# Second self-attention of a four-layer attention kernel: keys written by another queue, values projected later, fewer filler matmuls

## The chip, the cores and the metric

The kernel runs on one core of one Trainium2 chip. The metric is the device time in microseconds of one execution; the time before is the median of three runs. The profile is one execution of the program, recorded by the hardware's profiler.

## The reference, cut to what matters

Batch 2, 256 query tokens of width 128, a context of 512 tokens. Six attention layers in a row, with small layers between:

```
L0: SA0 self-attention (16 heads, distance bias), layernorm; CA0 cross-attention, layernorm, gated feed-forward, layernorm
L1: CA1 cross-attention (8 heads); u = layernorm(x) @ W_in.T @ Bmat
    scan over 256 tokens: s = silu(s @ A.T) + u_t;   x = x + states @ Cmat + mod
L2: SA2 self-attention: softmax(q k / 16) * triu, z reshaped without transposing the heads, layernorm
    CA2 cross-attention the same way, layernorm, feed-forward with relu, layernorm
L3: rmsnorm; CA3 cross-attention with a mask on keys; out @ Wo; rmsnorm(x + out)
```

## The kernel before, in words

**Units and groups.** A unit is one layer of one batch: units 0 and 1 are SA0, 2 and 3 CA0, 4 and 5 CA1, 6 and 7 SA2, 8 and 9 CA2, 10 and 11 CA3. The heads of a unit are taken in groups of four, numbered through the whole kernel: unit 6 has groups 20 to 23, unit 7 groups 24 to 27, unit 9 groups 32 to 35, unit 10 begins with group 36.

**A group's work.** `scores` (PE L842) writes a score tile into one of three PSUM banks (`ring`) and VectorE (DVE) reduces it to row maxima (L1278). When all tiles of the group are reduced, DVE writes the negative maxima as two bf16 parts (`shift_p`, L1286 and L1288). `shift` transposes them on PE and ScalarE (ACT) copies them into rows of `q_pack`: directly for the first group of most units and for group 21 (eight transposes L855, copy L1122), else through a small tile and a DMA by SP (two transposes L859, copy L1127, DMA L790). A `step` is one key tile of a group: four matmuls with keys as the stationary side into one of two exp banks (`st_ps`, L878), then one Exp by ACT (L1111). In SA2 GpSimd (POOL) multiplies the diagonal block with a triangle. `values` multiplies probabilities with values (L904 to L915); `drain` copies the sums out by ACT; `finish` transposes them on PE (L967) and DVE divides (L1297, L1300).

**Projections.** `kproj` and `qproj` are one f32 projection each (L1007); `vproj` is bias rows (L819) and one matmul per token tile (L1018), copied by ACT (L1199). Keys and queries are split into three bf16 parts (`ksplit`, `qsplit`; for SA2's keys DVE does it), and six DMAs each write them, row by row, into `k_odd` (`kload`, L777) and `q_pack` (`qload`, L738). All of these go through SP's queue, except unit 0's keys, which ACT's queue writes. The context of unit 10 is transposed on PE (`cT`, L995) and scaled by ACT (L1144).

**The scan.** 255 steps of a small matmul (L942) and a Silu (L1224), with a dense matmul between (L923). Behind it stand `ssm` (L1070, L1071), `xT` (L825), and the projections of units 6, 7 and 10.

**Dense matmuls.** `dense(n, steps)` issues n matmuls of 128x512 bf16 (L930) into an exp bank that is free, and nothing reads them. One stands behind every score tile of the first group of units 4, 5, 8 and 10 (`BETWEEN`), three behind that group's shift transposes, and 6, 10 and 24 while the queries of units 8 and 10 are written.

**The order.** All items are put in one list, `SCHED`, by `schedule()`. It takes the next item by the earliest start that it computes from `parts()` (the length of each item on each engine, written by hand) and `needs()` (which items stand before which). Each engine then goes through the list and does its own part of each item, in that order, waiting on semaphores. A line in `needs()` therefore both holds an item back and moves what the planner puts around it:

```
    def line(items, *first):
        before = list(first)
        for item in items:
            n.setdefault(item, []).extend(before)
            before = [item]
```

**Ends of units.** `tokd` (L1366, L1368) is DVE's scaling of a norm; for unit 8 its chain goes on with `stats` "c", `pow` on POOL, `norm` (L1357), transposes (`nT`, L825), XT by ACT (L1136), `qproj` of unit 10 and its `qload`. `zstore` and `zload` write and read SA2's and CA2's output through DRAM by SP.

Of the kernel before, what the change touches and what calls it, by code (L numbers as in the profile page):

```python
# [31 lines left out]
ACT = mybir.ActivationFunctionType  # L32
# [5 lines left out]
B, T, D = 2, 256, 128  # L38
# [7 lines left out]
TERMS = 6  # L46
Q_TERM = [0, 0, 0, 1, 1, 2]
K_TERM = [0, 1, 2, 0, 1, 0]
# [134 lines left out]
def parts(item):  # L183
# [6 lines left out]
    if kind == "values":  # L190
# [12 lines left out]
        "kproj": [("PE", 0.5 * wide), ("ACT", 0.4 * wide if wide == 1 else 1.2)], "ksplit": [("DVE", 1.5) if kind == "ksplit" and layer_of(item) in (SA0, SA2) else ("POOL", 1.3)], "krest": [("POOL", 1.3), ("ACT", 0.7)],  # L203
        "kload": [("ACT" if item == ("kload", 0) else "SP", 3.9), ("DMA", 2.2)],
        "vproj": [("PE", 0.6 * wide), ("ACT", 0.4 * wide)],
# [12 lines left out]
def needs():  # L218

    n = {}  # L220
# [6 lines that stand above are left out]
# [86 lines left out]
    for f in range(4):  # L313
        line([("glu", 3, f)], ("ffout", 2))
    line([("relu", 9)], ("ffout", 8))
    line([("win", 4)], ("ffout", 3))
    line([("win", 5)], ("uproj", 4))
# [6 lines left out]
    for b in range(B):  # L324
        line([("ssm", b), ("xT", b), ("qproj", 2 * SA2 + b), ("qsplit", 2 * SA2 + b), ("qload", 2 * SA2 + b)], ("scan",))
    line([("cnorm", 10)], ("scan",))
    return n

# [105 lines left out]

STEPS_AHEAD = {item: sum(i[0] == "step" for i in SCHED[:n]) for n, item in enumerate(SCHED) if item[0] in ("scores", "dense", "shift")}
IN_CHAIN = {"stats", "pow", "norm", "tokd", "zadd", "outmul"}
# [28 lines left out]
def build_program(nc, x_tok, x_t, ctx_tok, ctx_t, probs, mask, w, cols, rows, toks, ident, dist, slopes, tri, ones, out):  # L465
    with ExitStack() as stack:
        def sb(name, shape, dt=F32):
            return stack.enter_context(nc.sbuf_tensor(name, shape, dt))
# [61 lines left out]
        half = sb("half", [128, 8])  # L530
        q_scale = sb("q_scale", [128, 1])
        half_b = sb("half_b", [128, 4])
        cstats = sb("cstats", [128, 8, 6])
# [179 lines left out]
        def _(sp):  # L713
# [4 lines left out]
            for item in SCHED:  # L718
# [24 lines left out]
                elif item == ("kload", 1):  # L743
# [3 lines left out]
                    for part in range(PARTS):  # L747
# [4 lines left out]
                        for n in range(TERMS):  # L752
                            if K_TERM[n] == part:
                                sp.dma_start(k_term(1, n).rearrange("p (h t) -> p h t", t=T), kp[KSPLITS.index(1) % 2][:, part, 0:T]).then_inc(k_landed[1], 16)
                elif kind == "kload" and item != ("kload", 0):
                    u = item[1]
# [56 lines left out]
        def _(pe):  # L813
# [132 lines left out]
            for item in SCHED:  # L946
# [7 lines left out]
                elif kind == "shift":  # L954
                    shift(item[1])
                    if GROUPS[item[1]][1] == 0 and GROUPS[item[1]][0] in BETWEEN:
                        dense(3, STEPS_AHEAD[item])
                elif kind == "step":
# [136 lines left out]
        def _(act):  # L1095
# [7 lines left out]
            for item in SCHED:  # L1103
# [64 lines left out]
                elif item == ("kload", 0):  # L1168
# [3 lines left out]
                    for part in range(PARTS):  # L1172
                        if part < 2:
                            act.wait_ge(k_parts[0], part + 1)
                        else:
                            act.wait_ge(keys_split, KSPLITS.index(0) + 1)
                        for n in range(TERMS):
                            if K_TERM[n] == part:
                                act.dma_start(k_term(0, n).rearrange("p (h t) -> p h t", t=T), kp[KSPLITS.index(0) % 2][:, part, 0:T]).then_inc(k_landed[0], 16)
                elif kind == "krest":  # L1180
                    u = item[1]
# [37 lines left out]
                elif kind == "scan":  # L1219
                    act.wait_ge(scan_pre, 1)  # L1220
                    for t in range(1, T):
                        if t >= 2:
                            act.wait_ge(scan_h, t - 1)
                        nc.scalar.activation(G[:, t, :], scan_ps[:, (t - 1) * B:t * B], ACT.Silu).then_inc(scan_g, 1)  # L1224
                elif kind == "mod1":
                    src = filled(act, item)
# [425 lines left out]
```

## Time and profile before

| | |
|---|---|
| median of 3 runs | 627.26 us (621.99 to 707.47) |
| the profiled execution | 627.03 us |
| its span in the trace | 625.2 us |
| PE, DVE, ACT, POOL busy | 549.7, 308.9, 266.4, 123.8 us |
| mean granted clock of PE | 0.948 |

The span is what the trace shows between the first and the last instruction; the time has some 1.8 us around it. A busy PE is not PE at its peak: matmuls are pipelined and their ends are modelled. The chain follows the execution back from its last instruction, at each step to what released it.

### The profile page before, as it was taken

To read this page: it belongs to the slowest core of one execution; us is meant where nothing else is said; L and a number is where in the kernel's file an instruction comes from. 1 tells how busy PE (TensorE), PEld (TensorE's weight loads), DVE (VectorE), ACT (ScalarE), POOL (GpSimd) and SP (SyncE) were. 2 spreads that over 40 slices of the span, in tenths; PEclk is the share of its full clock that TensorE was granted. 3 is DMA by queue.
4 is the path that set the end of the run, shared out by engine and by line. 5 is a ranking of instruction groups with operands and counts; after the bars stand their busy time and mean duration, and the time that the engine had idled before them with its cause. 6 is when DMAs were issued, how large, how long until landed. Compare 5 with 4: busy or idle time off the path is not lost.

```text
span 625.2 us, 10448 instructions
## 1 busy us (share of the span) xinstructions
PE 549.7 (88%) x3946; PEld 287.8 (46%) x3946; DVE 308.9 (49%) x810; ACT 266.4 (43%) x578; POOL 123.8 (20%) x123
## 2 busy tenths in 40 slices
PE   4899888999988788999999999878888899799884
PEld 3665543346455243555555555544433334244332
DVE  4846488876267532000000000667577894577772
ACT  1246545564433353333333332255615557046553
POOL 9314500011020105910000000035711002010000
PEclk9999998999888988999999998679998999979997
DMA  5711310000220110000000000230140010200000
GB/s 152 290 52 41 79 53 25 2 2 2 77 51 0 43 35 0 2 1 0 1 2 1 0 1 0 78 79 3 18 86 22 15 19 1 43 1 21 7 11 10
DMA packets 41473, 20.78 MB, mean 33 GB/s; under 512 B 19462, under 2 KB 40511, under 8 KB 41280
## 3 DMA queue, kind: packets, MB, share of 16 engines
q1 hardware_dynamic: 38550, 15.42, 10.2%
q10 hardware_dynamic: 2872, 4.68, 2.1%
q8 instruction: 32, 0.52, 0.4%
q14 instruction: 19, 0.16, 0.1%
HBM read 6.54 MB, written 0.79 MB: 12 GB/s over the span
## 4 chain that ended last, share of the span: by engine, by line
PE 56%; DVE 22%; issue 6%; DMA 6%; ACT 5%; SPq 3%; POOL 1%; DVEq 0%; ACTq 0%; POOLq 0%
PE st_ps L923 13%; DVE rowmax L1278 13%; PE st_ps L942 8%; PE st_ps L878 6%; PE o_ps L915 5%; PE ring L842 5%; PE ring L1007 2%; PE ring L819 2%; SPq L738 2%; ACT probs_e L1111 2%; PE ring L1018 2%; DMA z_scratch<-attn 2%; DMA q_pack<-qp 2%; DVE shift_p L1286 1%; PE ring L967 1%
## 5 line engine op out<-in xcount | busy, mean ns | idle before, releaser
L1278 DVE TENSOR_REDUCE rowmax<-ring 128x1 f32<-128x512 f32 (+1 forms) x288 | 183.5, 683 | 37.0 <-PE ring L842 27.4
L1111 ACT ACTIVATE probs_e<-st_ps 128x1024 f32<-128x1024 f32 x144 | 144.7, 1024 | 93.9 <-PE st_ps L878 78.0
L923 PE MATMUL st_ps<-dist_sb,idb_sb 128*128 128x512 bf16 x268 | 104.4, 397 | 0.0
L1224 ACT ACTIVATE w_sb<-st_ps 64x2 f32<-64x2 f32 x255 | 42.1, 165 | 92.2 <-PE st_ps L942 92.1
L842 PE MATMUL ring<-k_odd,q_pack 96*128 96x256 bf16 (+1 forms) x224 | 64.0, 341 | 14.6 <-issue 4.8
L942 PEld LDWEIGHTS st_ps<-w_sb 64*64 64x64 f32 x508 | 47.7, 131 | 59.2 <-ACT w_sb L1224 59.2
L942 PE MATMUL st_ps<-w_sb 64*64 64x2 f32 x508 | 69.4, 204 | 0.4 <-ACT w_sb L1224 0.4
L1458 DVE TENSOR_TENSOR w_sb<-w_sb 64x512 f32<-64x512 f32 x1 | 0.7, 682 | 135.5 <-ACT w_sb L1224 135.5
L1497 POOL TENSOR_TENSOR rs<-ve,half 128x2 f32<-128x2 f32 x20 | 14.1, 704 | 263.7 <-DVE ve L1349 199.5
L878 PE MATMUL st_ps<-q_pack,k_odd 128*128 128x256 bf16 x320 | 54.8, 285 | 3.0 <-ACT probs_e L1111 2.2
L842 PE MATMUL ring<-k_even,q_pack 96*128 96x512 bf16 x128 | 46.4, 389 | 5.6 <-DVE rowmax L1278 3.6
L1514 POOL TENSOR_TENSOR kf<-kf,kp 128x512 f32<-128x512 f32 x8 | 9.3, 1158 | 176.4 <-ACT kf L1159 176.2
L842 PEld LDWEIGHTS ring<-k_odd,q_pack 96*128 96x128 bf16 x224 | 21.3, 103 | 46.0 <-DVE rowmax L1278 21.2
L915 PE MATMUL o_ps<-probs_e,v_even 128*16 128x256 f32 x512 | 41.6, 402 | 0.3
L878 PEld LDWEIGHTS st_ps<-q_pack,k_odd 128*128 128x128 bf16 x320 | 29.7, 101 | 24.9 <-issue 9.0
L1297 DVE RECIPROCAL rden<-ring 128x8 f32<-128x8 f32 x44 | 8.9, 203 | 61.9 <-PE ring L967 61.8
L878 PE MATMUL st_ps<-q_pack,k_even 128*128 128x256 bf16 x256 | 38.7, 277 | 0.5 <-ACT probs_e L1111 0.5
L878 PEld LDWEIGHTS st_ps<-q_pack,k_even 128*128 128x128 bf16 x256 | 22.1, 98 | 20.3 <-issue 11.0
L915 PE MATMUL o_ps<-probs_e,v_odd 128*16 128x256 f32 (+1 forms) x384 | 28.9, 385 | 0.6
L923 PEld LDWEIGHTS st_ps<-dist_sb,idb_sb 128*128 128x128 bf16 x268 | 26.0, 97 | 6.3 <-issue 2.0
L1122 ACT ACTIVATE q_pack<-ring 2x1024 bf16<-2x1024 bf16 x9 | 9.1, 1011 | 42.4 <-PE ring L855 42.4
L930 PE MATMUL st_ps<-dist_sb,idb_sb 128*128 128x512 bf16 x84 | 26.2, 402 | 0.0
(188 smaller groups left out, 662.3 us busy)
## 6 DMA issues: line engine op xcount, KB each, us to landing
q_pack<-qp SPq DMA_DIRECT2D x72, 64.0 KB, 2.0
k_even<-kp SPq DMA_DIRECT2D x24, 128.0 KB
k_odd<-kp SPq DMA_DIRECT2D x24, 128.0 KB, 2.4
w_sb<-in_w ACTq DMA_DIRECT2D x1, 2048.0 KB
k_odd<-kp SPq DMA_DIRECT2D x18, 64.0 KB
tok_sb<-in_toks ACTq DMA_DIRECT2D x1, 832.0 KB, 7.2
q_pack<-shift_t SPq DMA_DIRECT2D x35, 4.0 KB
ctxT_sb<-in_ctx_t SPq DMA_DIRECT2D x1, 512.0 KB, 6.3
```

What stands on the lines that cost most here:

```text
L738: sp.dma_start(q_term(u, n)[:, 0:HEADS[layer] * T].rearrange("p (h t) -> p h t", t=T), qp[b][:, Q_TERM[n], :]).then_inc(q_landed[u], 16)
L819: pe.matmul(dst[:, i * 128:(i + 1) * 128], ones_row[:, :], row_sb[:, ROW[name], :], start=(i == 0), stop=False, skip_group_check=True)
L842: last = nc.tensor.matmul(to, q_rows(u, 0, rows_n)[:, h * T + qt * 128:h * T + (qt + 1) * 128], k_rows(u, 0, rows_n)[:, h * n_keys:(h + 1) ...
L878: last = nc.tensor.matmul(to, k_rows(u, 0, rows_n)[:, h * n_keys + kt * 128:h * n_keys + (kt + 1) * 128], q_rows(u, 0, rows_n)[:, h * T:(h ...
L915: last = nc.tensor.matmul(o_ps[32 * j:32 * j + wide, 0:T], v[:, kt, heads_of(gi)[j], :], e[:, j * T:(j + 1) * T], start=(kt == 0), stop=(k ...
L923: nc.tensor.matmul(st_ps[1][:, 0:512], idb_sb[:, :], dist_sb[:, :, :].rearrange("p t k -> p (t k)"), start=True, stop=True)
L930: nc.tensor.matmul(st_ps[steps % 2][:, 0:512], idb_sb[:, :], dist_sb[:, :, :].rearrange("p t k -> p (t k)"), start=True, stop=True)
L942: nc.tensor.matmul(scan_ps[:, (t - 1) * B:t * B], W("at", S_STATE), G[:, t - 1, :], start=False, stop=(t == T - 1), skip_group_check=True) ...
L1111: nc.scalar.activation(probs_e[n % 3][:, :], st_ps[n % 2][:, :], ACT.Exp, scale=exp_scale(STEPS[n][0])).then_inc(exp_done, 1)
L1224: nc.scalar.activation(G[:, t, :], scan_ps[:, (t - 1) * B:t * B], ACT.Silu).then_inc(scan_g, 1)
L1278: nc.vector.tensor_reduce(rowmax[gi % 2][:, qt, j0:j0 + n], src[:, :].rearrange("p (h k) -> p h k", h=n), AX_X, ALU.max)\
L1497: nc.gpsimd.tensor_tensor(rs[b][:, :], ve[b][:, :], half[:, 0:QT], ALU.pow).then_inc(chain_s[b], 1)
```

## The change

Five things are done.

1. Unit 6's six key copies are issued by ACT's queue instead of SP's, where they stand in ACT's order.
2. Lines in `needs()` order the items behind the scan: unit 6's keys are split before its queries are projected, unit 7's keys and queries come behind that, and the values of units 6, 7 and 10 come behind the fourth score tile of group 20. Another holds the first score tile of group 22 back until the first step (64) and unit 6's values.
3. Another line puts unit 8's `tokd` ahead of a finish in unit 9.
4. The three dense matmuls behind the shift transposes of units 4, 5, 8 and 10 are gone. Those behind score tiles and while queries are written stay.
5. Behind the scan ACT does an Exp on one column, which brings the Exp table in there.

```diff
-        "kload": [("ACT" if item == ("kload", 0) else "SP", 3.9), ("DMA", 2.2)],
+        "kload": [("ACT" if item in (("kload", 0), ("kload", 6)) else "SP", 3.9), ("DMA", 2.2)],
...
+    line([("tokd", 8, "b"), ("finish", GROUP_AT[(9, 2)])])
+    line([("step", 64), ("scores", 22, 0)])
...
+    line([("ksplit", 6), ("qproj", 6), ("qsplit", 6), ("qproj", 7)])
+    line([("qproj", 6), ("kproj", 7)])
+    line([("qproj", 6), ("cT", 10), ("scores", 20, 3), ("vproj", 6), ("vproj", 7), ("vproj", 10)])
+    line([("vproj", 6), ("scores", 22, 0)])
...
                     shift(item[1])
-                    if GROUPS[item[1]][1] == 0 and GROUPS[item[1]][0] in BETWEEN:
-                        dense(3, STEPS_AHEAD[item])
...
+                elif item == ("kload", 6):
+
+                    act.wait_ge(keys_split, KSPLITS.index(6) + 1)
+                    act.wait_ge(late_cleared, 2)
+                    for n in range(TERMS):
+                        act.dma_start(k_term(6, n)[:, 0:16 * T].rearrange("p (h t) -> p h t", t=T), kp[KSPLITS.index(6) % 2][:, K_TERM[n], 0:T]).then_inc(k_landed[6], 16)
...
+                    nc.scalar.activation(table[:, :], half_b[:, 0:1], ACT.Exp)
```

PE behind the scan, from unit 6's first projection to the first steps (`XT` is the transposed input of units 6 and 7, `cT` the context of unit 10), before the change (line numbers differ by 6 to 14 between the kernels):

```order
L1007 MATMUL ring<-XT,w_sb 128x256
L819 MATMUL ring<-row_sb,ones_row 128x128 x2
L1018 MATMUL ring<-w_sb,XT 128x128 x2
L819 MATMUL ring<-row_sb,ones_row 128x128 x2
L1018 MATMUL ring<-w_sb,XT 128x128 x2
L1007 MATMUL ring<-XT,w_sb 128x256 x3
L995 MATMUL ring<-id_sb,cn 128x128 x4
L1018 MATMUL ring<-w_sb,cT 128x128 x4
L1007 MATMUL ring<-cT,w_sb 128x512
L842 MATMUL ring<-k_odd,q_pack 128x256 x12
L855 MATMUL ring<-idb_sb,shift_p 2x128 x8
L842 MATMUL ring<-k_odd,q_pack 128x256 x6
```

The same place on PE after the change, from the same projection on:

```order
L1013 MATMUL ring<-XT,w_sb 128x256 x3
L1001 MATMUL ring<-id_sb,cn 128x128 x4
L1013 MATMUL ring<-XT,w_sb 128x256
L1013 MATMUL ring<-cT,w_sb 128x512
L850 MATMUL ring<-k_odd,q_pack 128x256 x12
L863 MATMUL ring<-idb_sb,shift_p 2x128 x8
L827 MATMUL ring<-row_sb,ones_row 128x128 x2
L1024 MATMUL ring<-w_sb,XT 128x128 x2
L850 MATMUL ring<-k_odd,q_pack 128x256 x4
L886 MATMUL st_ps<-q_pack,k_odd 128x256 x4
L827 MATMUL ring<-row_sb,ones_row 128x128 x2
L1024 MATMUL ring<-w_sb,XT 128x128 x2
```

The values of units 6 and 7 (L819, L1018; after: L827, L1024) moved from between the projections to behind the first shift transposes and between the two steps; unit 10's values (on `cT`) moved out of the piece.

ACT at the same place before the change, from the end of the scan to the first copy of shift rows:

```order
L1139 ACTIVATE XT0<-ring0 128x256
L1139 ACTIVATE XT1<-ring1 128x256
L1159 ACTIVATE kf<-ring2,col_sb 128x256
L1199 ACTIVATE v_self0<-ring0 128x32x8
L1199 ACTIVATE v_self1<-ring1 128x32x8
L1159 ACTIVATE kf<-ring1,col_sb 128x256
L1144 ACTIVATE cT<-ring2,col_sb 128x512
L1199 ACTIVATE v_odd0<-ring0,flag 128x64x8
L1158 ACTIVATE kp0<-ring1 128x512
L1159 ACTIVATE kf<-ring1 128x512
L1184 ACTIVATE kp0<-kf 128x512
L1122 ACTIVATE q_pack0<-ring2 2x1024
```

ACT at the same place after the change:

```order
L1238 ACT_TABLE_LOAD
L1238 ACTIVATE table<-half_b 128x1
L1145 ACTIVATE XT0<-ring0 128x256
L1145 ACTIVATE XT1<-ring1 128x256
L1165 ACTIVATE kf<-ring2,col_sb 128x256
L1191 DMA k_odd1<-kp0 8x16x256 x6
L1165 ACTIVATE kf<-ring1,col_sb 128x256
L1150 ACTIVATE cT<-ring2,col_sb 128x512
L1164 ACTIVATE kp0<-ring1 128x512
L1165 ACTIVATE kf<-ring1 128x512
L1196 ACTIVATE kp0<-kf 128x512
L1128 ACTIVATE q_pack0<-ring2 2x1024
```

Six DMAs stand between the copy of unit 6's keys (`kf`) and that of unit 7's; the table load moved ahead of everything; the copies of the values (`v_self`, `v_odd`) left the piece.

DVE at the end of unit 9 before the change: `nrm` is unit 8's norm "b", `rden` and `attn` the finish of group 34.

```order
L1359 TENSOR_SCALAR nrm<-r,mv,rs 128x128 x2
L1297 RECIPROCAL rden<-ring 128x8
L1300 TENSOR_TENSOR attn<-ring,rden 128x32 x2
L1366 TENSOR_TENSOR r<-nrm,tok_sb 128x256
L1368 TENSOR_TENSOR X<-r,tok_sb 128x256
L1336 BN_STATS stats<-X 128x6 x2
```

DVE at the same place after the change:

```order
L1373 TENSOR_SCALAR nrm<-r,mv,rs 128x128 x2
L1380 TENSOR_TENSOR r<-nrm,tok_sb 128x256
L1382 TENSOR_TENSOR X<-r,tok_sb 128x256
L1350 BN_STATS stats<-X 128x6 x2
L1355 BN_AGGR mv<-stats 128x2 x2
L1359 TENSOR_TENSOR ve<-mv 128x2
L1361 SCALAR_TENSOR_TENSOR ve<-mv,ve 128x2
L1311 RECIPROCAL rden<-ring 128x8
L1314 TENSOR_TENSOR attn<-ring,rden 128x32 x2
```

The finish of group 34 moved from ahead of `tokd` to behind the statistics of the next norm.

## Rows read from the trace of the kernel before

**Rows 1.** The page, part 4: shares of the chain by engine.
```profile
PE 56%; DVE 22%; issue 6%; DMA 6%; ACT 5%; SPq 3%; POOL 1%; DVEq 0%; ACTq 0%; POOLq 0%
```

**Rows 2.** Chain behind the scan: start us, us, piece.
```profile
390.26 1.15 PE ring L819 x4
...
399.06 2.08 PE ring L1018 x8
...
401.13 1.71 PE ring L1007 x2
...
402.84 0.44 PE ring L842 x2
...
407.38 1.03 PE ring L855 x8
...
410.11 0.87 PE st_ps L878 x4
...
412.96 1.02 ACT q_pack L1122
```

**Rows 3.** Timeline there, ACT and PE weight loads: start us, us, instruction, [idle before].
```profile
397.46 0.47 ACT L1159 ACTIVATE kf<-ring,col_sb 128x256 f32<-128x256 f32 x1 [2.18 <-PE ring L1007]
...
398.31 0.69 ACT L1144 ACTIVATE cT<-ring,col_sb 128x512 f32<-128x512 f32 x1 [0.38 <-PE ring L995]
...
402.11 0.10 PEld L842 LDWEIGHTS ring<-k_odd,q_pack 96*128 96x128 bf16 x1 [0.85 <-DMA q_pack<-in_ones]
...
409.46 1.28 ACT L1111 ACT_TABLE_LOAD   x1
```

**Rows 4.** Timeline there, SP's queue.
```profile
392.38 3.90 SPq L777 DMA_DIRECT2D k_odd<-kp  x6
...
396.42 3.89 SPq L738 DMA_DIRECT2D q_pack<-qp  x6
```

**Rows 5.** Windows: busy us of each engine, granted clock, DMA share, GB/s.
```profile
394.00:395.00 1.00, 1.00 (x5) 0.99 (x5) 0.00 (x0) 0.10 (x1) 0.00 (x0) 0.50 0.34 88
...
403.00:404.00 1.00, 0.54 (x4) 0.15 (x1) 0.70 (x2) 0.96 (x2) 0.00 (x0) 0.87 0.42 114
```

**Rows 6.** Chain in SA2's running stage.
```profile
425.77 0.90 issue
```

**Rows 7.** Chain at the kernel's start.
```profile
10.64 4.53 DMA q_pack<-qp
```

**Rows 8.** Dense blocks and z: chain, and timeline of PE for 466.44.
```profile
181.06 1.05 PE st_ps L930 x3
...
220.03 1.39 PE st_ps L930 x3
...
466.44 0.82 PE L930 MATMUL st_ps<-dist_sb,idb_sb 128*128 128x512 bf16 x3
...
470.02 2.12 DMA z<-z_scratch
...
548.55 1.39 PE st_ps L930 x3
```

**Rows 9.** Windows at unit 5's first shift.
```profile
221.00:222.00 1.00, 1.00 (x3) 0.62 (x3) 0.00 (x0) 0.08 (x1) 0.00 (x0) 0.50 0.56 109
...
222.00:223.00 1.00, 1.00 (x7) 0.54 (x5) 0.37 (x1) 0.47 (x1) 0.00 (x0) 0.83 0.45 131
```

**Rows 10.** Timeline at the end of unit 9, DVE and SP.
```profile
526.62 0.60 DVE L1359 TENSOR_SCALAR nrm<-r,mv,rs 128x128 f32<-128x128 f32 x2 [0.89 <-POOL rs L1497]
...
532.86 1.32 SPq L797 DMA_DIRECT2D z_scratch<-attn  x2
```

**Rows 11.** Chain at the same place.
```profile
528.46 0.22 DVE rden L1297
...
532.32 0.45 PE ring L825 x2
...
534.61 0.66 SPq L738
```

More of the change, by code:

```diff
@@ L433 @@
         _uses[_k] += 1
-STEPS_AHEAD = {item: sum(i[0] == "step" for i in SCHED[:n]) for n, item in enumerate(SCHED) if item[0] in ("scores", "dense", "shift")}
+STEPS_AHEAD = {item: sum(i[0] == "step" for i in SCHED[:n]) for n, item in enumerate(SCHED) if item[0] in ("scores", "dense")}
 IN_CHAIN = {"stats", "pow", "norm", "tokd", "zadd", "outmul"}
@@ L531, in build_program @@
         q_scale = sb("q_scale", [128, 1])
+        table = sb("table", [128, 1])
         half_b = sb("half_b", [128, 4])
@@ L754, in _ @@
                                 sp.dma_start(k_term(1, n).rearrange("p (h t) -> p h t", t=T), kp[KSPLITS.index(1) % 2][:, part, 0:T]).then_inc(k_landed[1], 16)
-                elif kind == "kload" and item != ("kload", 0):
+                elif kind == "kload" and item not in (("kload", 0), ("kload", 6)):
                     u = item[1]
```

## The prediction

> **What bounds the kernel now.** I read the page's chain first: TensorE (PE) holds 56% of the chain that ended last and VectorE (DVE) 22% [rows 1], so an edit pays only where it moves PE or what PE waits for. The change touches four places, so I then read the chain in order of time at each.
>
> Behind the scan the chain is PE without a gap: the value projections of SA2 and its remaining projections, CA3's values, CA3's keys, and only then the first score tile, at 402.84. The first shift transposes start at 407.38, the first score step at 410.11, and ACT's copy of the second group's shift rows at 412.96 [rows 2]. Beside it ACT is nearly idle; it copies keys and context in between, and its Exp table comes in at 409.46. The first score tile's weights were already loaded at 402.11, the moment the queries' last copy had landed, so two things end there together: PE's own order and SP's queue [rows 3]. SP wrote the keys first, then the queries, 3.9 us each [rows 4]. PE's granted clock is at its lower level (0.50 of 2.4 GHz) here and comes up (0.87) only around the first scores [rows 5].
>
> **The change, behind the scan.** SP's queue loses six key copies. Before, it reached the queries' landing at 402.11 with 3.9 us of keys ahead; without them (and their 0.14 us gap) that is 398.1, and since DVE splits the query behind the keys, about 0.8 later: 398.9. ACT gets the six issues, and they stand ahead of all else it does: from 392.38, when the keys are split, to 396.28 [rows 4]. Behind them are queued the copy of batch 1's keys (0.47) and the context copy cT (0.69) [rows 3], so cT is ready at about 397.6 instead of 399.0; PE's key projection of unit 10 waits for it and takes 1.71 [rows 2], and the first score tile comes at 399.4. Before it came at 402.84: 3.4 us earlier. PE has lost 4.6 us of values (four pieces like the one of 1.15 at 390.26 [rows 2]) and 2.08 of CA3's values from this stretch, but ACT's queue takes 3 us of that as a new wait: by this count cT is transposed by 393, and then PE stands.
>
> Now the way from there to ACT's copy of group 21's shift rows, which took 412.96 - 402.84 = 10.1. DVE's part up to the first shift transposes stays 4.54. From there PE has to do, in order: transposes 1.03, values of unit 6 2.30, two score tiles 0.88, a step 0.87, values of unit 7 2.30, a step 0.87, transposes 1.03 [rows 2]: 9.28 at the lower clock, half of it (4.64) at the upper. At the lower clock the copy starts at 399.4 + 4.54 + 9.28 = 413.2, 0.3 late; at the upper throughout, 408.6, 4.3 early. I take the lower, as the rows of this place are: a stretch of back-to-back values and projections (394 to 395, PE busy for all of it) stood at 0.50, and the new order has more standing still in it [rows 5]. The table load is hidden in both: before, it ended (410.74) while PE was still in its step, now it lies in ACT's idle time behind the scan. That is worth nothing, and costs nothing, since ACT has nothing to do for longer than 1.28 us there, and the Copy and Identity activations behind the scan ran without a load of their own.
>
> CA3's values (unit 10) are now in the running SA2 stage; if the clock is at its upper level there, they take half of 2.08, 1.04. PE waits there 0.90 each round for an exp, ahead of a small copy by ACT [rows 6]; the new order takes one such wait away. Ends 0.1 and 1.04; I take 0.5. Together this place costs **0.8**. Its ends are 4.2 gained and 2.7 lost; the loss is with the queries landing late: at the kernel's start, where both queues write at once as now here, a query copy took 4.53 us to land [rows 7], which from 396.3 gives 400.8, another 1.4.
>
> The Trainium skill ("DMA: Bandwidth & Descriptors", section Issuing engines are not separate DMA queues) says that DMAs of different issuing engines run on the same 16 engines and interleave, and that two issuers save only issue time. It speaks against this part: by that rule in its strictest reading the copies need as long as before, and the time is that of the second half of rival 2.
>
> **No dense matmuls behind the shift transposes.** Three matmuls go at each of four places. On the chain they stand with 1.05 (unit 4), 1.39 (unit 5) and 1.39 (unit 10). At unit 8 they ran 0.82 beside the z transfer of unit 7, which held DVE's queue until 472.1; that cover stays, so nothing is gained there [rows 8]. Sum 3.83. But what comes behind them moves forward into the stretch where the clock is low (unit 5: 0.50 in 221 to 222 [rows 9]), so work that ran at the upper clock now runs at half. If all of it does, half the gain is left, 1.9. I take **2.7** gained, between the ends, since part of what follows waits for ACT's copy and not for PE.
>
> **tokd ahead of finish.** Unit 8's last norm was done at 527.2 [rows 10], but its tokd stood on DVE behind the finish of group 34, whose reciprocal came at 528.46. Now tokd starts 1.7 earlier. The transposes that follow at 532.32 [rows 11] cannot come 1.7 earlier, as the unit's last values stand ahead of them on PE and wait for exps that the change does not move; and the queries' copies (534.61) stand on SP behind the z stores (532.86, 1.32 long), which come only about 0.5 earlier, since their finish now stands behind these transposes. So copies start at about 533.8: **0.8** gained. Ends 0 and 1.7.
>
> **Sum.** -2.7 - 0.8 + 0.8 = -2.7 against the profiled execution's 627.03 (span 625.2): **624.3**. The median of the runs, 627.26, is the same within 0.3; one run of 621.99 shows that the kernel itself scatters by some 5 us. About 2% (12.5 us) is what a measurement can tell from no change.
>
> **Rivals.** (1) The clock comes up early behind the scan, by the second block of values. Then values 7, the step and the transposes (4.20) take half: 2.1 less, 622.2. For it: back-to-back projections ended in a rise before (0.87 in 403 to 404); against: the new wait for ACT. Chance 0.2.
>
> (2) The gains are covered, in one of two ways. The steps behind the dense matmuls wait for ACT's copy of the shift rows, 1.02 us long (the one at 412.96 [rows 2] is of this kind), which starts when the dense matmuls do; where nothing else is ready, only 0.4 of 1.39 goes: -0.4 at two places, -0.8 and +0.8 give 626.2. Or the two queues together move no more than one did: SP's queue alone moved 88 and 114 GB/s in two microseconds of this stretch [rows 5]; if that is the most, then the queries land at 402 as before; then the first place costs 3.4 and not 0.8, 626.9. Against the first: at units 4 and 5 PE's queue holds projections and scores between. Against the second: SP's copies came 0.65 apart, which is the time of an issue [rows 4]. I call it 626.5, chance 0.15.
>
> (3) Slower: the clock stays low for longer. Mechanism: the dense matmuls kept PE busy while it had only narrow transposes, and the clock came back behind them (unit 5, dense until 221.4: 0.50 until 222, 0.83 in the microsecond behind it [rows 9]). If without them each low stretch lasts 3 us longer, PE loses 1.5 in each; at three places and in SA2's start 6.0, against 3.83 removed: +2.2 instead of -2.7, and the other two terms cancel: 629.2. It decides from a low stretch 2.6 us longer per place, as then half of it exceeds the 1.28 removed. Against: at unit 5 and 10 PE is busy with real matmuls directly behind. Chance 0.12.
>
> The Trainium skill ("TensorE: Matmul & The Clock Gate", section Part 4: PE-mode transpose) says that transposes do not count as busy for the clock as matmuls do. By that rule rival 3 is what happens and the time is its 629.2; the trace does not decide it, as dense matmuls stood behind every such block.
>
> **How the numbers follow.** Forecast 0.48, with its own range 622.5 to 626.0; rivals 0.2, 0.15 and 0.12; 0.05 for something else. The range for 8 in 10: the best ends together give 627.03 - 3.83 - 1.7 - 4.2 = 617.3, the slower rival 629.2, and with half a microsecond more of each low stretch 630.5; 617.5 to 630.5. Faster than 614.7 is beyond the best ends: 0.03. Slower than 639.8 needs an attention stage at the lower clock from end to end: 0.03. Within 2%: 0.94.
>
> **What would show it.** In the profile after: the first score tile 7.0 us behind the first copy of unit 6's keys, where it was 10.5; PE idle for some 3 us ahead of unit 10's key projection, while ACT issues; ACT's second shift copy 20.9 behind that first key copy, where it was 20.6; no dense block behind the transposes, and the low clock there no longer than before; unit 10's query copies 0.8 nearer to unit 8's norm (before 7.4 from 527.2 to 534.6). The prediction is wrong if the first scores still wait for a copy, if the clock is up at the first block of values, or if low stretches grow at units 5 and 10.

## The result, and the profile after

The changed kernel takes 630.31 us in the median (624.03 to 705.95, 12 runs), the kernel before beside it 623.56 (618.56 to 707.47, 12 runs). The ratio of after to before is 1.0077, 95% interval 1.0040 to 1.0113: 4.8 us slower (2.5 to 7.0), where 2.7 less was forecast. The profiled execution took 628.89 us (span 626.9), inside the range of 617.5 to 630.5. Some executions of every kernel here run at a granted clock of about 0.81 and take some 700 us; they are counted in the two medians, while all ratios leave them out, and with them the few that are over 1.5% above the fastest of their kernel.

The page of after shows how the chain is shared among the engines, against [rows 1]:

```profile
PE 55%; DVE 22%; DMA 6%; issue 6%; ACT 5%; SPq 4%; POOL 1%; DVEq 0%; POOLq 0%; ACTq 0%
```

The shares hardly move, so they can't tell where the time went; the place behind the scan can. First its timeline (start us, us, engine, instruction), for the queues of ACT and SP and for PE's wait, against [rows 3, 4]:

```profile
389.09 4.22 ACTq L1191 DMA_DIRECT2D k_odd<-kp  x6
...
389.53 4.12 SPq L746 DMA_DIRECT2D q_pack<-qp  x6
...
393.69 0.64 SPq L750 DMA_DIRECT2D q_pack<-in_ones  x1
...
393.79 0.68 ACT L1150 ACTIVATE cT<-ring,col_sb 128x512 f32<-128x512 f32 x1
...
394.52 2.07 PE L1013 MATMUL ring<-cT,w_sb 128*128 128x512 f32 x2 [3.86 <-ACT cT L1150]
...
399.74 3.20 PE L850 MATMUL ring<-k_odd,q_pack 96*128 96x256 bf16 x12 [3.15 <-DMA q_pack<-in_ones]
```

Two queues do issue at once, and PE stands 3.86 us for ACT, both as predicted. But PE then stands again, 3.15 us, for the queries' last copy. The chain in order of time shows why, and what follows to ACT's copy of group 21's shift rows, against [rows 2]:

```profile
393.69 6.01 DMA q_pack<-in_ones
...
399.74 3.21 PE ring L850 x12
...
403.70 1.01 PE ring L863 x8
404.71 1.15 PE ring L827 x4
405.86 1.15 PE ring L1024 x4
407.01 0.85 PE ring L850 x4
407.87 0.85 PE st_ps L886 x4
408.72 1.15 PE ring L827 x4
409.87 1.15 PE ring L1024 x4
411.02 0.87 PE st_ps L886 x4
...
412.96 1.02 ACT q_pack L1128
```

The last small copy of the queries took 6.01 us from issue to landing. So the first score tile comes 10.65 us behind the first copy of unit 6's keys (399.74 - 389.09), where it was 10.46 (402.84 - 392.38) and where I had said 7.0. The way from there to ACT's second copy is 13.2 us (I had 13.8, before it was 10.1), with the two blocks of values in it, 2.30 each, at the lower clock.

**How much a trace can be trusted here.** The scan's last sum on DVE, in before, in after, and in a kernel that is the same as before up to 527 us (tokd_only, below):

```profile
383.08 0.68 DVE L1458 TENSOR_TENSOR w_sb<-w_sb 64x512 f32<-64x512 f32 x1 [135.47 <-ACT w_sb L1224]
```

```profile
379.35 0.68 DVE L1472 TENSOR_TENSOR w_sb<-w_sb 64x512 f32<-64x512 f32 x1 [135.64 <-ACT w_sb L1236]
```

```profile
377.55 0.68 DVE L1459 TENSOR_TENSOR w_sb<-w_sb 64x512 f32<-64x512 f32 x1 [135.65 <-ACT w_sb L1225]
```

After looks 3.7 us ahead here, and one is tempted to book it to the removed dense matmuls. But the third kernel has them, has before's instructions, and is 5.5 us ahead. The granted clock falls to 0.50 for some microseconds at places that move from one execution to the next. So absolute times of two traces say little here. I compare distances between landmarks, over the traces in the table, and where I can between stretches with the same granted clock. In us (start to start, the sum's start as zero; q10, q11: first query copy of units 10 and 11):

| kernel | values | first key copy | ACT's copy 21 | z store of unit 6 | end of span | q10 to q11 |
|---|---|---|---|---|---|---|
| before | old | 9.30 | 29.88 | 54.72 | 242.12 | 39.42 |
| tokd_only | old | 9.30 | 30.09 | 55.73 | 242.45 | 39.87 |
| dense_again | old | 9.31 | 29.89 | 56.78 | 242.59 | 38.05 |
| dense_tokd | old | 9.23 | 28.50 | 53.27 | 238.28 | 38.02 |
| values_back | all ahead | 9.71 | 31.50 | 55.10 | 240.69 | 39.01 |
| tokd_v10 | unit 10's late | 9.35 | 29.43 | 55.07 | 240.95 | 37.88 |
| best_all | unit 10's late | 9.50 | 28.85 | 54.43 | 240.60 | 39.93 |
| after | all late | 9.74 | 33.61 | 60.30 | 247.55 | 39.74 |
| scan_place | all late | 9.49 | 32.85 | 58.43 | 247.82 | 40.43 |
| keys_on_sp | all late | 9.44 | 32.38 | 58.28 | 243.82 | 39.19 |
| k7_hold | all late | 9.25 | 32.56 | 58.46 | 243.26 | 38.46 |
| filler | all late | 9.31 | 32.19 | 58.24 | 244.95 | 38.64 |
| small_keys | all late | 9.49 | 31.01 | 57.38 | 242.89 | 38.52 |

### The profile page after: what moved, and what is told of

Same layout as the page of the kernel before. It is cut to its first block, busy times and chain, and to the rows that moved or that the text cites. A ratio compares the mean times of both kernels' runs of the same rounds, so it can differ in the third digit from the quotient of the medians.

```text
span 626.9 us, 10425 instructions
## 1 busy us (share of the span) xinstructions
PE 544.8 (87%) x3934; PEld 284.1 (45%) x3934; DVE 307.1 (49%) x810; ACT 267.1 (43%) x579; POOL 123.5 (20%) x123
## 3 DMA queue, kind: packets, MB, share of 16 engines
q1 hardware_dynamic: 37734, 15.03, 10.1%
## 4 chain that ended last, share of the span: by engine, by line
PE 55%; DVE 22%; DMA 6%; issue 6%; ACT 5%; SPq 4%; POOL 1%; DVEq 0%; POOLq 0%; ACTq 0%
PE st_ps L931 13%; DVE rowmax L1292 13%; PE st_ps L950 8%; PE st_ps L886 6%; PE ring L850 6%; PE o_ps L923 6%; SPq L746 3%; DMA q_pack<-qp 2%; ACT probs_e L1117 2%; PE ring L827 2%; PE ring L1013 2%; PE ring L1024 1%; DVE shift_p L1300 1%; PE ring L973 1%; DMA z_scratch<-attn 1%
## 5 line engine op out<-in xcount | busy, mean ns | idle before, releaser
L931 PE MATMUL st_ps<-dist_sb,idb_sb 128*128 128x512 bf16 x268 | 103.4, 392 | 0.0
L850 PE MATMUL ring<-k_odd,q_pack 96*128 96x256 bf16 (+1 forms) x224 | 66.1, 353 | 16.9 <-DMA q_pack<-qp 7.6
L923 PE MATMUL o_ps<-probs_e,v_even 128*16 128x256 f32 x512 | 40.1, 390 | 0.5 <-ACT o_sb L1123 0.4
L1544 POOL TENSOR_TENSOR probs_m<-probs_e,tri_sb 128x512 f32<-128x512 f32 x16 | 20.4, 1274 | 26.0 <-PE o_ps L919 16.2
```

The costliest lines, as they stand in the source:

```text
L850: last = nc.tensor.matmul(to, q_rows(u, 0, rows_n)[:, h * T + qt * 128:h * T + (qt + 1) * 128], k_rows(u, 0, rows_n)[:, h * n_keys:(h + 1) ...
L923: last = nc.tensor.matmul(o_ps[32 * j:32 * j + wide, 0:T], v[:, kt, heads_of(gi)[j], :], e[:, j * T:(j + 1) * T], start=(kt == 0), stop=(k ...
L931: nc.tensor.matmul(st_ps[1][:, 0:512], idb_sb[:, :], dist_sb[:, :, :].rearrange("p t k -> p (t k)"), start=True, stop=True)
L1544: nc.gpsimd.tensor_tensor(probs_m[n % 2][:, :, :], src, tri_sb[:, :].unsqueeze(1).broadcast_to([128, 4, 128]), ALU.mult).then_inc(masked, 1)
```

## Experiments: one part at a time

Each is an edit of before or of after; "ratio" is the time over that of the kernel before on the same chip, with its 95% interval.

**dense_only and dense_again** are one kernel, before with this edit:

```diff
                     shift(item[1])
-                    if GROUPS[item[1]][1] == 0 and GROUPS[item[1]][0] in BETWEEN:
-                        dense(3, STEPS_AHEAD[item])
```

> The kernel before, without the three dense matmuls behind the shift transposes of units 4, 5, 8 and 10; nothing else is changed. Theory A (the loss of the whole change lies behind the scan): the scan ends 3.5 to 4 us earlier than before (383.1), as in the changed kernel (379.35), the gain stays through SA2, whose order is the old one, and the span falls by 3 to 4 us. Rival B (the dense matmuls kept TensorE's clock up): the 3.7 us come here too ahead of the scan, but low stretches at SA2 and unit 10 grow and eat them, span within 1 us of 625.2 or above.

> The kernel before without the three dense matmuls behind the shift transposes (the same kernel as dense_only, for more times and a profile that can be read). My term says 2.7 us less, ratio 0.9957. By the local rows the gain at unit 4 is 0.8 to 1.1 us, at unit 5 0.3 to 0.7, at unit 10 1.5. Theory C (low stretches of the clock move with the work and come back later): local gains are there, but the way from unit 10's queries to unit 11's is shorter by 0.8 at most, and the ratio is 0.998 to 1.002.

Measured: ratio 0.9995 (0.9940 to 1.0050), and the second time 0.9996 (0.9967 to 1.0025), that is 0.25 us less, give or take 1.8. The 2.7 us of my term lie just outside. Theory A of the first expectation, 3 to 4 us, falls, and with it the reading of the scan's end. The ratio is what theory C of the second said, but not its local gains: by the rows further down they are 0.55 at unit 4, 0.1 to 0.6 at unit 5 and 0 to 0.8 at unit 10, less than the 0.8 to 1.1 and the 1.5 expected at units 4 and 10. The way from q10 to q11 became 1.4 shorter, more than theory C allowed, but tokd_v10, which has the dense matmuls, shows 37.88: this landmark scatters by more than the effect.

**scan_place** is after with the dense matmuls kept and the tokd line taken out: the place behind the scan alone.

> The new place behind the scan alone: ACT's queue writes unit 6's keys, values behind the fourth score tile, Exp table loaded behind the scan; the dense matmuls stand as before and tokd stays behind finish. Theory A: up to the scan nothing moves (last sum at 383.1), the first scores come some 3 us earlier against the scan's end than the old 19.8, but ACT's copy of group 21's shift rows comes 3 to 4 us later than 412.96 (about 416.7), and unit 6's z store 5 to 6 us later than 437.8; span 629 to 631. Rival B (the dense matmuls' absence holds the clock down in SA2): with them kept, the clock comes up as before and the span is within 1.5 us of 625.2.

Measured: ratio 1.0054 (1.0018 to 1.0089), 3.4 us slower. ACT's copy 21 comes 3.0 us later behind the scan's sum and unit 6's z store 3.7, as theory A said in kind (5 to 6 for the z store was too much: I had read it off after's one trace). The first scores, which it had some 3 us earlier against the scan's end than 19.8, came at 19.6 (397.22 - 377.58), so they were not earlier. Rival B falls: the dense matmuls are there, and the loss too. The place behind the scan carries the loss.

**tokd_only** is before with one line more:

```diff
+    line([("tokd", 8, "b"), ("finish", GROUP_AT[(9, 2)])])
```

> The kernel before with one line of the order more: unit 8's tokd ahead of finish 34, nothing else. My term says the first copy of unit 10's queries is issued 0.8 us earlier, at 533.8 where it was 534.61, and the span falls by 0.8. Rival: the z store of unit 9, whose finish moved behind, stands ahead of them in SP's queue and the first copy is not earlier than 534.4, span within 0.3 of before.

Measured: ratio 0.9994 (0.9955 to 1.0034), which can't tell 0.8 us. The traces can, as all is alike from unit 8's z store on. SP's queue in before and in after, and in before and in tokd_only PE's first score tile of unit 10:

```profile
508.95 1.35 SPq L797 DMA_DIRECT2D z_scratch<-attn  x2
...
534.61 3.99 SPq L738 DMA_DIRECT2D q_pack<-qp  x6
...
540.37 0.39 PE L842 MATMUL ring<-k_odd,q_pack 96*128 96x512 bf16 x1 [1.17 <-DMA q_pack<-qp]
```

```profile
511.07 1.34 SPq L805 DMA_DIRECT2D z_scratch<-attn  x2
...
534.65 1.31 SPq L805 DMA_DIRECT2D z_scratch<-attn  x2
...
536.00 4.35 SPq L746 DMA_DIRECT2D q_pack<-qp  x6
```

```profile
535.23 0.39 PE L843 MATMUL ring<-k_odd,q_pack 96*128 96x512 bf16 x1 [2.34 <-DMA q_pack<-qp]
```

From unit 8's z store to the first copy of unit 10's queries: 25.66 us before, 24.93 after. It is 25.66 or 25.67 in the three traces without the line and 24.91 to 24.93 in all ten with it. The copies start 0.74 us earlier, where I had 0.8. But PE waits for the last of them, and the six now take 4.35 us instead of 3.99, as the later ones stand for DVE's split of the queries. So the first score tile of unit 10 comes 31.42 us behind that z store in before (31.42 to 31.48 without the line) and 31.12 in tokd_only, whose z store is at 504.11 (30.99 to 31.22 with it): 0.33 gained in the mean.

**keys_on_sp** is after with the six key copies of unit 6 back in SP's queue.

> The changed kernel with unit 6's keys written from SP's queue again, ahead of the queries; values stay behind the fourth score tile. Theory A1 (two queues that write at once: the queries' last copy needed 6 us to land): here it needs under 2.5 us again, the queries land within 1 us of the changed kernel's 10.65 us behind the first key copy (first scores 9.5 to 11), so ACT's queue gained nothing at all, and the span is within 1 us of 626.9. Rival A2 (ACT's queue did gain): the first scores come 2 us or more later than in the changed kernel and the span rises by as much.

Measured: ratio 1.0049 (1.0007 to 1.0091), span 620.7. The chain's wait and PE's line for the first score tile:

```profile
394.26 1.85 DMA q_pack<-in_ones
```

```profile
396.15 3.20 PE L850 MATMUL ring<-k_odd,q_pack 96*128 96x256 bf16 x12 [7.40 <-DMA q_pack<-in_ones]
```

The first key copy was issued at 386.32, so the first scores come 9.83 behind it: with one queue no later than with two (10.65 in after, 10.15 in scan_place). A1 holds, A2 falls (the span of 620.7 is not within 1 us of 626.9, but spans of two traces wander by that much). And the row shows what the late values threw away: PE stands 7.40 us for a landing, a wait in which before projected 4.6 us of values for nothing.

## Experiments: the two queues, the values, the clock

**values_back** is after, with the values ahead of the scores, **values_back_sp** the same with the keys on SP:

```diff
-    line([("qproj", 6), ("cT", 10), ("scores", 20, 3), ("vproj", 6), ("vproj", 7), ("vproj", 10)])
-    line([("vproj", 6), ("scores", 22, 0)])
+    line([("qproj", 6), ("cT", 10), ("vproj", 6), ("vproj", 7), ("vproj", 10), ("scores", 20, 0)])
```

> The changed kernel, but all values projected ahead of the first score tile again, in TensorE's wait behind the query projection; keys stay on ACT's queue. Theory A (the late values are the loss; TensorE waited for the queries' landing anyway): the first scores still come 10.5 us behind the first key copy, and ACT's copy of group 21's shift rows comes 29 to 30.5 us behind the scan's last sum, where it was 33.6 in the changed kernel and 29.9 before; the ratio to before is 0.995 to 1.000. Rival (the new order of splits and copies costs, or two queues do): the copy stays at 32 us or later and the ratio is above 1.003.

> As values_back, with unit 6's keys from SP's queue. If two queues together move no more than one, the queries land 9.7 us behind the first key copy, no later than with ACT's help, and the copy of group 21's shift rows comes 28.5 to 30 us behind the scan's sum; the ratio is within 0.002 of values_back. If ACT's queue gains anything, this one is later by it.

Measured: 1.0015 (0.9975 to 1.0055) and 1.0017 (0.9982 to 1.0052); traces are read of the first alone. Unit 6's z store is back at 55.10, where the old order has 53.3 to 56.8 and the late values 58.2 to 60.3. So the late values are the loss. Copy 21, at 31.50, lies between the 29 to 30.5 of theory A and the 32 of its rival: PE stands 3.37 us for ACT, which is still issuing the six copies, and its own order reaches the first score tile 12.8 us behind the first key copy, behind the landing. ACT's queue gains nothing that the times show.

**k7_hold** is after with one wait:

```diff
                     sp.wait_ge(keys_split, KSPLITS.index(u) + 1)
+                    if u == 7:
+                        sp.wait_ge(q_landed[6], 16 * (TERMS + 1))
```

> The changed kernel, but SP starts batch 1's key copies only when unit 6's queries have all landed. In the changed kernel the last small copy of the queries needed 6.0 us, with the six key copies of ACT ahead of it and six of batch 1 issued behind it. Theory T (the key and query copies of unit 6, 13 in all, fill the transport between them): the last copy still lands 5 us or more after its issue, the first scores stay 10 to 10.7 us behind the first key copy, ratio 1.005 or more. Rival (batch 1's keys take the transport away): it lands in under 4 us, first scores at 8.5 us or less, ratio 1.001 to 1.004.

**small_keys** is k7_hold with the six copies on ACT's queue cut in bytes:

```diff
-act.dma_start(k_term(6, n)[...].rearrange("p (h t) -> p h t", t=T), kp[...][:, K_TERM[n], 0:T])
+act.dma_start(k_term(6, n)[...].rearrange("p (h t) -> p h t", t=T)[:, :, 0:16], kp[...][:, K_TERM[n], 0:16])
```

> k7_hold, where ACT's six key copies carry only the first 16 of 256 tokens of each head (a sixteenth of the bytes, as many issues), so unit 6's scores and all behind them are computed from incomplete keys. In k7_hold 13 copies on two queues landed 9.6 us behind the first, as late as on one queue. If bytes in flight set this, the last query copy now lands about 2 us behind its issue and the first scores come 7.0 to 7.5 us behind the first key copy, the 7.0 that my prediction had. If number of copies or two queues at once set it, they come at 9 us or later.

The timelines of k7_hold and of small_keys (one execution), key copies, last query copy and first score tile (PEld is PE's weight load):

```profile
386.59 4.20 ACTq L1193 DMA_DIRECT2D k_odd<-kp  x6
...
391.21 0.63 SPq L750 DMA_DIRECT2D q_pack<-in_ones  x1
...
396.19 3.19 PE L852 MATMUL ring<-k_odd,q_pack 96*128 96x256 bf16 x12 [2.12 <-DMA q_pack<-in_ones]
```

```profile
387.20 4.22 ACTq L1193 DMA_DIRECT2D k_odd<-kp  x6
...
391.82 0.63 SPq L750 DMA_DIRECT2D q_pack<-in_ones  x1
...
393.93 0.10 PEld L852 LDWEIGHTS ring<-k_odd,q_pack 96*128 96x128 bf16 x1 [0.80 <-DMA q_pack<-in_ones]
...
394.50 1.06 PE L852 MATMUL ring<-k_odd,q_pack 96*128 96x256 bf16 x4
```

In k7_hold no other copies are issued until the landing; still the first scores come 9.60 behind the first key copy, and its ratio is 1.0051 (1.0017 to 1.0085). Neither side had the landing, 4.94 us, quite right; some of after's 6.01 may be batch 1's keys, but filler, which issues them too, had 9.49. In small_keys, which leaves fifteen sixteenths of unit 6's keys unwritten and has the same issues on the same two queues, the first weights are loaded 6.73 us behind the first key copy and the tile runs at 7.30. So the bytes in flight set the landing, and not the number of copies. Thirteen copies, twelve of them of 64 KB, take 9.5 to 10.7 us on two queues. On one they take 9.7 to 9.9, and 10.6 and 10.7 in tokd_only and tokd_v10, where one issue took some 0.8 us longer. My 7.0 is what two queues would give if the transport had room all the way. Windows of k7_hold from two microseconds behind its first key copy on, and the first of these for keys_on_sp, show how much it had (window, its length, busy us of PE, PEld, DVE, ACT and POOL, granted clock, DMA share, GB/s):

```profile
388.60:390.60 2.00, 0.00 (x0) 0.00 (x0) 0.78 (x2) 0.00 (x0) 0.00 (x0) 1.00 0.58 150
390.60:392.60 2.00, 0.60 (x1) 0.50 (x2) 1.09 (x4) 1.05 (x2) 0.00 (x0) 0.54 0.63 103
392.60:394.60 2.00, 1.48 (x2) 0.00 (x0) 1.40 (x4) 0.00 (x0) 0.00 (x0) 0.50 0.42 92
394.60:396.60 2.00, 0.41 (x3) 0.28 (x4) 0.00 (x0) 0.68 (x2) 0.00 (x0) 0.50 0.03 3
```

```profile
388.30:390.30 2.00, 0.45 (x2) 0.00 (x0) 1.90 (x7) 0.00 (x0) 0.00 (x0) 1.00 0.37 100
```

At first two queues move more than one, 150 GB/s against 100; then the rate falls to 103 and 92, and the small copy lands some 1.5 us after nearly all bytes have moved. Why the rate falls, no run shows.

**filler** is after with matmuls of no use in PE's two waits:

```diff
+                if item in (("kproj", 10), ("scores", 20, 0)):
+                    dense(8 if kind == "kproj" else 6, 64)
```

> The changed kernel with 8 matmuls of no use ahead of unit 10's key projection and 6 ahead of the first score tile, into TensorE's two waits behind the scan (3.9 and 3.2 us). If the late values are dear because the clock is down when they come (0.50 from 394 to 419), the clock comes up by the first scores, the way from the first shift copy to the second falls from 8.2 us to 5 to 6, and the ratio falls from 1.0077 to about 1.003. If the clock stays down however busy TensorE is, the way stays 8 us and the ratio 1.006 or more.

Windows of filler, and ACT's two shift copies:

```profile
398.00:402.00 4.00, 2.42 (x8) 0.89 (x8) 1.95 (x6) 0.53 (x2) 0.00 (x0) 1.00 0.47 105
...
406.00:410.00 4.00, 3.81 (x20) 3.15 (x21) 1.27 (x4) 1.39 (x2) 0.00 (x0) 0.50 0.36 101
```

```profile
407.24 1.01 ACT L1130 ACTIVATE q_pack<-ring 2x1024 bf16<-2x1024 bf16 x1 [2.72 <-PE ring L863]
415.44 1.01 ACT L1130 ACTIVATE q_pack<-ring 2x1024 bf16<-2x1024 bf16 x1
```

The clock was up at the first scores (402.05), and down again (0.50) by the values: the way between the two copies is 8.20, as in after (8.21), and the ratio 1.0107 (1.0059 to 1.0154). So matmuls of no use ahead of the scores, as many as these, do not make the late values cheap. What they would cost at the upper clock no run shows.

**dense9** is before with `dense(9, ...)` for `dense(3, ...)`.

> The kernel before with nine dense matmuls, not three, behind the shift transposes at each of the four places. If three cost their length on the path (1.05 to 1.39 each), six more cost 2.6 us at the lower clock or 1.3 at the upper at each of units 4, 5 and 10, together 4 to 8 us, and 0 at unit 8: ratio 1.006 to 1.013. If ACT's copy (1.02 us) covers the first ones only, the same. Rival (they pay for themselves by bringing the clock up): ratio 0.998 to 1.003.

Measured: 1.0111 (1.0066 to 1.0155), 6.9 us: 0.38 (0.23 to 0.54) for each of 18 further matmuls at units 4, 5 and 10, if unit 8's cost nothing. That is between the 0.22 that one takes at the upper clock (in tokd_v10 PE's next matmul starts 0.66 behind the first of three) and the 0.46 of [rows 8], so it agrees with further ones costing their full length. The first three cost less, as the rows at equal clocks show. Unit 10's first group at the upper clock, with the dense matmuls (tokd_v10), PE and ACT:

```profile
542.84 0.61 PE L857 MATMUL ring<-idb_sb,shift_p 128*2 128x128 bf16 x8 [0.87 <-DVE shift_p L1290]
543.38 0.82 PE L932 MATMUL st_ps<-dist_sb,idb_sb 128*128 128x512 bf16 x3
...
544.78 1.04 PE L880 MATMUL st_ps<-q_pack,k_odd 128*128 128x256 bf16 x8
```

```profile
543.48 1.01 ACT L1124 ACTIVATE q_pack<-ring 2x1024 bf16<-2x1024 bf16 x1 [16.10 <-PE ring L857]
545.41 1.94 ACT L1113 ACTIVATE probs_e<-st_ps 128x1024 f32<-128x1024 f32 x2 [0.92 <-PE st_ps L880]
```

and without them (dense_tokd):

```profile
547.53 0.61 PE L856 MATMUL ring<-idb_sb,shift_p 128*2 128x128 bf16 x8 [0.88 <-DVE shift_p L1287]
...
549.24 0.39 PE L843 MATMUL ring<-k_odd,q_pack 96*128 96x512 bf16 x1 [0.21 <-ACT q_pack L1121]
549.47 1.04 PE L879 MATMUL st_ps<-q_pack,k_odd 128*128 128x256 bf16 x8
```

```profile
548.17 1.01 ACT L1121 ACTIVATE q_pack<-ring 2x1024 bf16<-2x1024 bf16 x1 [16.25 <-PE ring L856]
550.11 1.94 ACT L1110 ACTIVATE probs_e<-st_ps 128x1024 f32<-128x1024 f32 x2 [0.92 <-PE st_ps L879]
```

From the transposes to the step (L880, L879) it is 1.94 us in both, from ACT's copy to the first exp 1.93 and 1.94. The step waits for ACT's copy of the shift rows, 1.01 long, and the dense matmuls ran under it. Measured from ACT's copy to its next `o_sb` copy, in pairs of traces whose granted clock runs alike: unit 4 12.93 with and 12.38 without (14.41 and 13.85 with a low stretch at the copy), unit 5 8.47 and 8.35 (9.63 and 9.08), unit 10 14.10 and 14.10 (15.68 and 14.92). The dense matmuls of the three places cost 0.67 us in all at the upper clock and 1.87 at the lower. At unit 4 they are not hidden: PE has projections to do behind the transposes there (1.99 us of them in after).

## Experiments: a version that beats both

**dense_tokd** is before with the edits of dense_only and tokd_only. **tokd_v10** is before with the tokd line and this one, which moves unit 10's values alone (2.08 us in [rows 2]); units 6's and 7's stay where PE would wait anyway:

```diff
+    line([("scores", 20, 3), ("vproj", 10)])
```

**best_all** is tokd_v10 without the dense matmuls.

> The kernel before with two of the three parts of the change: no dense matmuls behind the shift transposes, tokd ahead of finish. The place behind the scan stays old. By the terms -2.7 and -0.8: ratio 0.9944. By theory C: -0.8 and next to nothing, 0.997 to 1.000.

> The kernel before with tokd ahead of finish, and of the values only CA3's (unit 10) behind the fourth score tile; keys from SP, values of units 6 and 7 where they were. TensorE's own order then reaches the first score tile about 2 us earlier than 10.46 behind the first key copy, so the queries' landing at 9.73 sets it: 0.7 gained there, 0.7 by tokd, and 1.0 paid where CA3's values now stand in SA2: ratio 0.998 to 1.001, a copy of group 21's rows 29.2 behind the scan's sum (29.9 to 30.1 before).

> tokd_v10 (tokd ahead of finish; of the values only CA3's behind the fourth score tile; keys from SP) and in addition no dense matmuls behind the shift transposes. By the rows at equal clocks these cost 0.55 (unit 4), 0.12 (unit 5) and 0 (unit 10) at the upper clock and 0.56, 0.60 and 0.76 at the lower, so 0.7 to 1.9 us below tokd_v10: ratio 0.9937 to 0.9956 against 0.9967. By my first term, 2.7 us, 0.9924. If their absence brings longer low stretches, 0.997 or more.

Measured: dense_tokd 0.9968 (0.9936 to 0.9999), tokd_v10 0.9967 (0.9941 to 0.9992), best_all 0.9964 (0.9926 to 1.0001). tokd_v10 is a version that beats both, by 2.1 us against before. Its first score tile waits for the landing and no longer for PE's own order:

```profile
396.95 3.20 PE L844 MATMUL ring<-k_odd,q_pack 96*128 96x256 bf16 x12 [1.90 <-DMA q_pack<-in_ones]
```

But the landing is late here, 10.65 behind the first key copy where 9.73 was expected, as one of the query issues took longer. Copy 21 comes 29.43 behind the scan's sum, and 28.85 in best_all (29.2 expected). That the moved values bring this gain is not shown: dense_tokd, which leaves them in place, has the same ratio, its first score tile waits for the landing too (1.94 us), and its copy 21 comes at 28.50. What the runs show is that moving them does no harm that can be seen in the times, where moving units 6's and 7's as well does. That best_all is not clearly below tokd_v10 agrees with a gain of 0.7 us and does not support 1.9; the intervals decide neither.

## Why the prediction was wrong, step by step

**The first score tile 3.4 us earlier: failed, and this is the step that cost the sign.** I took SP's issue times for the transport: without six key copies ahead of them the queries "reach" their landing at 398.1. With one queue the copies keep the pace of their issues (in keys_on_sp the last lands 1.85 us behind its own); with two the bytes bind them. The landing is 9.5 to 10.7 us behind the first key copy with two queues and 9.7 to 10.7 with one; only with fewer bytes (small_keys) it comes at 6.7. My own sign of being wrong, first scores that still wait for a copy, is there. The second half of rival 2 had this landing, though not its reason: the 88 and 114 GB/s of [rows 5] are not the most, as two queues moved 150 for two microseconds. I gave the two halves together 0.15. The Trainium skill ("DMA: Bandwidth & Descriptors", section Issuing engines are not separate DMA queues) has the rule that two issuers share the same engines and save issue time only; k7_hold against keys_on_sp, 9.60 and 9.83 us, agrees with it.

**The way from there to ACT's second copy: right.** I had 13.8 at the lower clock, it took 13.2, at a clock of 0.50 throughout. So PE's work behind the scores (9.28 forecast, 9.26 measured from the transposes on) was right. With the first step gone, this leaves the place 3.4 us too late instead of 0.8, as the second half of rival 2 had it, beyond my worst end of 2.7. The traces say 3.6: unit 6's z store 58.7 behind the scan's sum in the mean of five traces with late values, 55.1 in four with the old order. small_keys is the test of the whole sum: where the copies land as I assumed, copy 21 comes 21.5 behind the first key copy, 20.6 before and 20.9 forecast; its z store, 57.4 behind the sum, is still later than the old order's mean.

**PE stands some 3 us for ACT ahead of unit 10's keys: right** (3.86), and harmless, as it stood for the landing next.

**No dense matmuls, -2.7: mis-sized.** Alone it measured -0.25 us, give or take 1.8; rows at equal clocks give -0.67 to -1.87. The miss is that I took most of the matmuls' length on the chain (3.83) as gained, while at units 5 and 10 ACT's copy of the shift rows, which the step needs, hides all or part of them; at unit 4 it does not (0.55). That was the first half of rival 2, and its doubt about unit 4 was right.

**tokd ahead of finish, -0.8: right for the start of the copies (0.74), mis-sized for the kernel.** I ended the term at the first query copy. The scores wait for the last, which is issued 0.35 earlier; the first score tile gains 0.33.

**The Exp table, worth nothing: right.** In after it is loaded at 379.26 (1.28 us), in time in which ACT has nothing to do.

**Rival 1 and rival 3.** The clock did not come up by the second block of values (rival 1). It was at 0.50 until about 418 in after, past the first two shift groups; in before it had been up at 403 to 406, and down again at 408 to 412. Windows of after:

```profile
410.00:414.00 4.00, 3.78 (x20) 2.36 (x20) 0.61 (x2) 2.42 (x3) 2.11 (x2) 0.50 0.22 57
414.00:418.00 4.00, 3.98 (x28) 1.96 (x28) 2.90 (x7) 1.02 (x1) 0.38 (x2) 0.50 0.00 0
418.00:422.00 4.00, 3.50 (x38) 1.71 (x36) 2.08 (x3) 1.78 (x3) 2.25 (x2) 0.82 0.00 1
```

Rival 3 forecast the total best (629.2) but not by its mechanism: dense_again is not slower than before, and the mean granted clock of the traces is 0.954 in four of them with the dense matmuls and 0.955 in eight without. That dense matmuls stood behind every such block was not so in before: unit 6's first shift transposes [rows 2] have none behind them. The Trainium skill ("TensorE: Matmul & The Clock Gate", section Part 4: PE-mode transpose) says that transposes do not count as busy for the clock as matmuls do; taken as a reason for a loss here, no run bears it out.

**The sum.** 3.6 for the place, -0.33 for tokd and -0.67 to -1.87 for the dense matmuls give 1.4 to 2.6 us slower; measured are 4.8 (2.5 to 7.0). The times of the parts say much the same: scan_place, 3.4 slower, and dense_tokd, 2.0 faster, add up to 1.4, give or take 3 (an estimate from their two intervals). Three near relatives of after gave 1.0049, 1.0051 and 1.0107. The middle of the measured interval lies 2.2 to 3.4 us above these sums, no more than the intervals allow; whether a part of it is real, and what it would be, stays open.

## What to carry to other kernels

Copies that leave one queue back to back, at the pace of their issues, can still be near what the transport carries: here a second queue raised the rate for two microseconds and brought the last landing no nearer. Before moving copies to a second queue, look how long they need when more of them are in flight, not at the issue times alone. Work that an engine does ahead of a landing is free as long as the landing ends last; taken out of that wait and put behind it, it costs its full length at the clock of that place. And a term should end at what the next engine waits for, the last copy and not the first. Where two traces of one program differ by 5 us, book nothing to an edit from absolute times: measure landmark to landmark, and compare stretches with the same granted clock.

## What was not expected of the hardware

Twelve SBUF copies of 64 KB and a small one land in 9.5 to 10.7 us, 74 to 83 GB/s over the stretch (12 x 65.5 kB), on one queue or two, though two queues moved 150 GB/s at first. An issue on a queue took 0.65 us alone and 0.70 with two queues at work (3.90 and 4.22 for six); in two traces one issue took some 0.8 longer. The low stretches of the clock wander between executions of the same instructions: at unit 4's first shift, before had one (0.50 from 182 to 184) and tokd_only had none. ACT's copy there came 3.3 us earlier in tokd_only (177.79 against 181.09), at unit 5's 4.5 (215.60 against 220.07), and the scan's end 5.5.
